# Sparse attention: VectorE's operations in another order, and a tile's rows finished by ScalarE and GpSimd

## The chip, the cores and the metric

The kernel runs on one core of a Trainium2 chip. The metric is the device time of one execution in microseconds. Three runs of the kernel before gave a median of 2178.59 us (2174.86 to 2180.11). Five engines work side by side, each with a queue of its own, and they wait for each other through semaphores: TensorE (PE, with its weight loads PEld), VectorE (DVE), ScalarE (ACT), GpSimd (POOL) and SyncE (SP, which issues DMAs).

## The reference

Two layers work on `x` of shape (2, 2048, 128). The change touches one part alone, the attention of the second layer:

```python
iq = (x @ w_iq.T + b_iq).reshape(B, S, IDX_HEADS, IDX_DIM)     # 4 heads of 64
ik = x @ w_ik.T + b_ik
iw = x @ w_iw.T + b_iw
head_scores = relu(einsum('bqhd,bkd->bhqk', iq, ik))
index_scores = einsum('bhqk,bqh->bqk', head_scores, iw)
_, top_idx = top_k(index_scores, 32)                           # 32 of 2048 keys for each query
logits = einsum('bqd,bkd->bqk', Q, K) * scale + attn_bias      # -inf where a key isn't chosen
attn_out = einsum('bqk,bkd->bqd', softmax(logits), V)
return attn_out @ w_o.T + b_o                                  # and x = x + that
```

The rest (two expert layers, a gated linear recurrence, a second kind of attention with its experts) is the same in both kernels.

## The kernel before

`attention_select` (line 2464) runs once for each of the two batches. Queries are taken in 16 tiles of 128 rows, one after the other, in a software pipeline that each engine has written out by hand as its own loop. A tile's scores are 128 x 2048. They are made in eight units of 128 x 1024: unit k belongs to index head k // 2 and to the half k % 2 of the keys.

For tile n the work is:

- PE: `score_units` (L2613), two 1024-column buffers in PSUM in turn; `take_logits` (L2619), the attention logits in four chunks of 512 columns of `p_l`; `transpose_probs` (L2627), `attend` (L2634) and `project` (L2640), which write into the same `p_l`. The output projection is in columns 128 to 255 of `p_l`, so chunk 0 of the next logits waits until it has been read (`finished`).
- ACT: `rectify` (L2691) each unit; `weigh` (L2698) units 0 to 4; `exponentials` (L2702) over 2048 columns; `keep_transposed` (L2709); `keep_output` (L2713).
- POOL: `sum_units` (L2556) adds units 0 to 4 into `score`. Units 0 to 3 of tile n + 1 wait until DVE has added the last unit of tile n; unit 4 waits for DVE's cut of tile n. Between them are small copies (`first_pair` L2536, `last_pair` L2539, `take_weights` L2542, `take_queries` L2547).
- DVE: `select` does in this order: the late units 5, 6 and 7 (L2767); 32 MAX8 over spans of 64 columns (L2789); a small reduce, four rounds of MAX8 and MATCH_REPLACE8 over 256 candidates (L2794, L2795); the reciprocal of the previous tile's row sums (L2846); one more MAX8 (L2798); `finish_rows` of the previous tile (L2852), which multiplies the projection by the reciprocal and adds `x`; a flag per row (L2801), sent by SP's DMA into one row; the cut (L2806), a mask over 2048 columns; then two `masked_logits` (L2840), first for the upper half of the columns and then for the lower, with the reduce of the flags (L2815) between them. A register load and a branch (L2821) decide whether the tile's selection is made again in full (L2827 to L2832). The last step releases ACT's exponentials (L2835).

In DVE's code `link` gives an instruction a semaphore and makes the queue wait for it at once. The order on each engine is the order of the program; there is no planner. DVE's loop holds two tiles in one pass, ACT's four, PE's one, POOL's two. One batch's next stage (`attention_project` of batch 1, or the layer behind it) starts when the last tile's rows are in `x`.

Of the kernel before, what the change touches and what calls it, by code (L numbers as in the profile page):

```python
# [6 lines left out]
P = 128  # L7
# [4 lines left out]
ALU = mybir.AluOpType  # L12
ACT = mybir.ActivationFunctionType
AX = mybir.AxisListType.X
# [2449 lines left out]
def attention_select(nc, tag, g, b, x, qt, kt, v, iqt, ikt, iw):  # L2464
# [12 lines left out]
    with Scope(nc, tag) as s:  # L2477
# [15 lines left out]
        ot = s.sb("ot", [P, P])  # L2493
        p_s = s.ps("p_s", [P, 2, HALF])
# [25 lines left out]
        finished = s.counter("finished", 1)  # L2520
        block = s.block()
# [10 lines left out]
        def _(pool):  # L2532
            pool.sem_inc(summed.sem, STEPS)

# [24 lines left out]
            def body(n, par, ahead=2):  # L2559
# [4 lines left out]
                if ahead > 0:  # L2564
                    pool.wait_ge(masked.sem, masked.free(n + 1))
                    pool.wait_ge(added.sem, added.ready(LATE * n + LATE - 1))
                    sum_units(n + 1, 1 - par, range(FREE))

                    pool.wait_ge(cut.sem, cut.ready(n))
                    sum_units(n + 1, 1 - par, range(FREE, STEPS))  # L2570
# [16 lines left out]
            body(0, 0)  # L2587
# [5 lines left out]
            body(N - 1, 1, ahead=0)  # L2593

# [86 lines left out]
        def _(act):  # L2681
            act.sem_inc(rectified.sem, 2)

# [16 lines left out]
            def exponentials(n):  # L2700
                act.wait_ge(masked.sem, masked.ready(n))
                nc.scalar.activation(prob[:, :], prob[:, :], ACT.Exp, bias=least[:, :], scale=-1.0, accum_out=total[:, :]).then_inc(exped.sem, 1)  # L2702
# [8 lines left out]
            def keep_output(n):  # L2711
                act.wait_ge(attended.sem, attended.ready(n))
                nc.scalar.activation(ot[:, :], p_l[:, 0:P], ACT.Copy).then_inc(o_kept.sem, 1)  # L2713

            def body(n, behind=True, ahead=2):
# [12 lines left out]
                if ahead > 0:  # L2728
                    rectify(n + 1, (4, 5))
                    weigh(n + 1, 2, (0,))  # L2730
                    rectify(n + 1, (6, 7))
# [19 lines left out]
            keep_output(N - 1)  # L2751

        @block.vector
        def _(dve):
            dve.sem_inc(added.sem, LATE)
            dve.sem_inc(finished.sem, 1)
# [13 lines left out]
            def select(n, par, behind=True):  # L2770
# [14 lines left out]
                dve.wait_ge(added.sem, added.ready(LATE * n + LATE - 1))  # L2785
                dve.sem_inc(vdone, 1)
                restart()
                for k in range(SPANS):
                    last = nc.vector.max(cand[:, k, :], score[:, par, :].rearrange("p (j k) -> p k j", k=SPANS)[:, k, :])  # L2789
# [8 lines left out]
                link(nc.vector.max(after[:, :], every))  # L2798
                if behind:
                    finish_rows(n - 1)  # L2800
# [5 lines left out]
                nc.vector.tensor_scalar(prob[:, :], score[:, par, :], best[:, 7:8], -MASKED, ALU.is_lt, ALU.mult).then_inc(cut.sem, 1)  # L2806
                dve.wait_ge(cut.sem, cut.ready(n))
# [4 lines left out]
                link(masked_logits(1, -NONE))  # L2812
                dve.wait_ge(flags_in, 16 * n + 16)
                dve.wait_ge(logits.sem, logits.ready(n))
                nc.vector.tensor_reduce(again[:, :], unsure_row[:, :], AX, ALU.max).then_inc(vdone, 1)  # L2815
                masked_logits(0, half_least[:, :]).then_inc(row_least.sem, 1)

                steps[0] += 1
                dve.wait_ge(vdone, steps[0])
# [14 lines left out]
                dve.wait_ge(row_least.sem, row_least.ready(n))  # L2834
# [13 lines left out]
            def finish_rows(n):  # L2848
                dve.wait_ge(inverted.sem, inverted.ready(n))
                dve.wait_ge(projected.sem, projected.ready(n))  # L2850
                rows = x[:, bass.ds(n + N * b, 1), :].rearrange("p a d -> p (a d)")
                nc.vector.scalar_tensor_tensor(rows, p_l[:, P:2 * P], inv[:, :], rows, ALU.mult, ALU.add)\  # L2852
                    .then_inc(finished.sem, 1)

# [6 lines left out]
            finish_rows(N - 1)  # L2861
# [194 lines left out]
```

## Time and profile before

| | us |
|---|---|
| median of 3 runs | 2178.59 |
| the profiled execution | 2178.87 |
| its span | 2177.1 |
| PE busy | 1566.5 (72%) |
| DVE busy | 1537.5 (71%) |
| ACT busy | 1124.0 (52%) |
| POOL busy | 934.2 (43%) |

The busy shares are means over stages that have different limits. The two calls of `attention_select` lie at about 1173 to 1547 us and 1612 to 1964 us of the span. In rows of the timeline the columns are the start in us, the duration in us, the engine, the line, the operation, output<-input, the count, and in brackets how long the engine was idle before it and who ended that. "DVEq" is DVE's queue: register, semaphore and branch instructions.

### The profile page before, as it was taken

To read this page: it belongs to the slowest core of one execution; us is meant where nothing else is said; L and a number is where in the kernel's file an instruction comes from. 1 tells how busy PE (TensorE), PEld (TensorE's weight loads), DVE (VectorE), ACT (ScalarE), POOL (GpSimd) and SP (SyncE) were. 2 spreads that over 40 slices of the span, in tenths; PEclk is the share of its full clock that TensorE was granted. 3 is DMA by queue.
4 is the path that set the end of the run, shared out by engine and by line. 5 is a ranking of instruction groups with operands and counts; after the bars stand their busy time and mean duration, and the time that the engine had idled before them with its cause. 6 is when DMAs were issued, how large, how long until landed. Compare 5 with 4: busy or idle time off the path is not lost. (4 is left out here: it accounts for less than half of the span.)

```text
span 2177.1 us, 27252 instructions
## 1 busy us (share of the span) xinstructions
PE 1566.5 (72%) x6887; PEld 1095.8 (50%) x6887; DVE 1537.5 (71%) x3991; ACT 1124.0 (52%) x1695; POOL 934.2 (43%) x772
## 2 busy tenths in 40 slices
PE   3879964848765898376547888867678888877572
PEld 3357752324522676255335666545455666654551
DVE  6227858485631686576975999899649889986778
ACT  2416643553332565224534888856248888853254
POOL 1645870140046487211114776644127666632021
PEclk9979986979677899677868999988879999988586
DMA  7322325000011332200010000000000000000001
GB/s 283 121 80 69 101 72 240 1 0 0 1 33 45 98 100 70 84 1 1 0 39 1 1 0 0 0 0 0 0 0 1 0 0 0 0 1 1 1 0 39
DMA packets 39524, 80.76 MB, mean 37 GB/s; under 512 B 13328, under 2 KB 21520, under 8 KB 38800
## 3 DMA queue, kind: packets, MB, share of 16 engines
q1 hardware_dynamic: 29072, 56.61, 7.5%
q0 software_dynamic: 9216, 19.02, 2.7%
q10 hardware_dynamic: 1152, 4.19, 0.5%
q8 instruction: 30, 0.49, 0.1%
q14 instruction: 54, 0.44, 0.1%
HBM read 39.64 MB, written 40.14 MB: 37 GB/s over the span
## 5 line engine op out<-in xcount | busy, mean ns | idle before, releaser
L2613 PE MATMUL ea_p_s<-e_ikt,ea_iqs 128*128 128x512 f32 x1024 | 298.7, 436 | 33.2 <-ACT ea_relu L2691 25.5
L2691 ACT ACTIVATE ea_relu<-ea_p_s 128x1024 f32<-128x1024 f32 x256 | 249.9, 1031 | 90.5 <-PE ea_p_s L2613 90.2
L2556 POOL TENSOR_TENSOR ea_score<-ea_relu,ea_score 128x1024 f32<-128x1024 f32 x96 | 227.9, 2390 | 90.8 <-DVE ea_prob L2806 86.4
L2613 PEld LDWEIGHTS ea_p_s<-e_ikt,ea_iqs 128*128 128x128 f32 x1024 | 193.3, 196 | 117.3 <-issue 38.9
L2556 POOL TENSOR_TENSOR ea_score<-ea_relu,e_tiebreak 128x1024 f32<-128x1024 f32 x64 | 151.2, 2381 | 101.7 <-DVE ea_score L2767 93.5
L2789 DVE MAX8 ea_cand<-ea_score 128x8 f32<-128x64 f32 x1024 | 183.1, 263 | 7.7 <-DVE ea_score L2767 7.7
L2698 ACT ACTIVATE ea_relu<-ea_relu,ea_early_weights 128x1024 f32<-128x1024 f32 x160 | 181.0, 1160 | 5.8 <-POOL ea_early_weights L2542 5.8
L2767 DVE SCALAR_TENSOR_TENSOR ea_score<-ea_relu,e_iw,ea_score 128x1024 f32<-128x1024 f32 x96 | 125.4, 1360 | 59.7 <-POOL ea_score L2556 40.3
L2619 PE MATMUL ea_p_l<-e_kt,ea_qs 128*128 128x512 f32 x256 | 128.3, 608 | 12.8 <-DVE g_x L2852 12.8
L2627 PE MATMUL ea_p_l<-g_ident,ea_prob 128*128 128x128 f32 x512 | 71.3, 299 | 81.2 <-ACT ea_prob L2702 81.2
L2634 PE MATMUL ea_p_l<-ea_probt,e_v 128*128 128x128 f32 x1024 | 124.9, 281 | 6.8 <-ACT ea_probt L2709 6.8
L2634 PEld LDWEIGHTS ea_p_l<-ea_probt,e_v 128*128 128x128 f32 x1024 | 119.7, 196 | 13.1 <-ACT ea_probt L2709 13.1
L2627 PEld LDWEIGHTS ea_p_l<-g_ident,ea_prob 128*128 128x128 f32 x512 | 63.2, 155 | 96.8 <-ACT ea_prob L2702 96.8
L2702 ACT ACTIVATE ea_prob<-ea_prob,ea_least 128x2048 f32<-128x2048 f32 x32 | 64.1, 2003 | 60.1 <-DVEq L2835 60.1
L768 POOL DMA_INDIRECT y_rows<-ce_outs,ce_name x80 | 85.7, 1071 | 21.2 <-issue 21.2
L768 POOL DMA_INDIRECT y_rows<-ae_outs,ae_name x80 | 85.6, 1070 | 21.2 <-issue 21.2
L561 POOL DMA_INDIRECT x_slots<-cx_xn,c_slot x64 | 62.1, 970 | 48.4 <-issue 48.1
L561 POOL DMA_INDIRECT x_slots<-ax_xn,a_slot x64 | 61.7, 964 | 48.9 <-SPq L55 29.7
L2619 PEld LDWEIGHTS ea_p_l<-e_kt,ea_qs 128*128 128x128 f32 x256 | 44.7, 192 | 57.1 <-DVE g_x L2852 35.2
L2709 ACT ACTIVATE ea_probt<-ea_p_l 128x1024 f32<-128x1024 f32 x64 | 62.6, 1023 | 16.6 <-PE ea_p_l L2627 13.3
L2536 POOL CAST ea_iqs<-e_iqt 128x256 fp32r (+1 forms) x32 | 29.3, 916 | 87.6 <-issue 51.0
L366 ACT ACTIVATE ce_hid<-ce_p_h,ce_bias 128x512 f32<-128x512 f32 (+1 forms) x96 | 57.2, 618 | 13.9 <-PE ce_p_h L334 12.6
(710 smaller groups left out, 4183.7 us busy)
## 6 DMA issues: line engine op xcount, KB each, us to landing
x_slots<-early_zeros SPq DMA_DIRECT2D x16, 650.0 KB, 7.5
y_rows<-early_zeros SPq DMA_DIRECT2D x16, 512.0 KB, 11.4
ae_rows<-x_slots SPq DMA_DIRECT2D x8, 650.0 KB, 5.3
ce_rows<-x_slots SPq DMA_DIRECT2D x8, 650.0 KB, 5.4
ae_weights<-w_top SPq DMA_DIRECT2D x16, 256.0 KB, 3.0
ce_weights<-w_top SPq DMA_DIRECT2D x16, 256.0 KB, 2.8
g_x<-x SPq DMA_DIRECT2D x4, 512.0 KB, 6.0
af_w1t<-w1t_top SPq DMA_DIRECT2D x1, 2048.0 KB, 8.9
```

The costliest lines, as they stand in the source:

```text
L561: pool.indirect_dma_start(g.x_slots, bass.IndirectOffsetOnAxis(ap=slot[:, k, t:t + 1], axis=0), xn[:, t, :], None).then_inc(scattered[t // ...
L768: pool.indirect_dma_start(g.y_rows, bass.IndirectOffsetOnAxis(ap=name[:, at:at + 1], axis=0), outs[:, at, :], None).then_inc(sent, 16)
L2556: nc.gpsimd.tensor_tensor(part, relu[:, k, :], part if k >= HALVES else tiebreak[:, side(k)], ALU.add)\
L2613: last = nc.tensor.matmul(p_s[:, k % 2, c * GROUP:(c + 1) * GROUP], iqs[:, h, :], ikt[:, part, at:at + GROUP], start=(part == 0), stop=(pa ...
L2619: last = nc.tensor.matmul(p_l[:, c * GROUP:(c + 1) * GROUP], qs[:, :], kt[:, c * GROUP:(c + 1) * GROUP], start=True, stop=True)
L2627: last = nc.tensor.transpose(p_l[:, k * P:(k + 1) * P], prob[:, k * P:(k + 1) * P], g.ident)
L2634: last = nc.tensor.matmul(p_l[:, 0:P], v[:, k, :], probt[:, k * P:(k + 1) * P], start=(k == 0), stop=(k == N - 1))
L2691: nc.scalar.activation(relu[:, k, :], p_s[:, k % 2, :], ACT.Relu).then_inc(rectified.sem, 1)
L2698: nc.scalar.activation(relu[:, k, :], relu[:, k, :], ACT.Copy, scale=early_weights[:, h:h + 1]).then_inc(weighed.sem, 1)
L2702: nc.scalar.activation(prob[:, :], prob[:, :], ACT.Exp, bias=least[:, :], scale=-1.0, accum_out=total[:, :]).then_inc(exped.sem, 1)
L2767: nc.vector.scalar_tensor_tensor(part, relu[:, k, :], weight(n, k // HALVES), part, ALU.mult, ALU.add)\
L2789: last = nc.vector.max(cand[:, k, :], score[:, par, :].rearrange("p (j k) -> p k j", k=SPANS)[:, k, :])
```

## The change

DVE:

- the late units no longer end in one wait. The first 16 MAX8 take the lower half of the columns and wait for unit 6; the other 16 take the upper half and wait for unit 7;
- `finish_rows` is gone from DVE;
- the cut is made in two instructions of 1024 columns, upper half first;
- the flags' reduce comes behind the first masked half without a wait of its own, and one wait ahead of the second masked half covers all three;
- after the second masked half DVE goes on without waiting for it. ACT waits for it instead (`row_least`).

ACT gets `scale_rows`, which writes `scaled = projection * reciprocal`, 128 x 128, between the weighing of unit 4 and the rectifying of unit 6. POOL gets `add_rows`, which adds `scaled` to `x`, between units 3 and 4. `finished` now comes from ACT.

```diff
+            def add_rows(n):
+                pool.wait_ge(finished.sem, finished.ready(n))
+                rows = x[:, bass.ds(n + N * b, 1), :].rearrange("p a d -> p (a d)")
+                nc.gpsimd.tensor_tensor(rows, scaled[:, :], rows, ALU.add).then_inc(rows_added.sem, 1)
...
                     sum_units(n + 1, 1 - par, range(FREE))
-
-                    pool.wait_ge(cut.sem, cut.ready(n))
+                if behind:
+                    add_rows(n - 1)
+                if ahead > 0:
+
+                    pool.wait_ge(cut.sem, cut.ready(HALVES * n + 1))
                     sum_units(n + 1, 1 - par, range(FREE, STEPS))
...
             def exponentials(n):
+                act.wait_ge(row_least.sem, row_least.ready(n))
                 act.wait_ge(masked.sem, masked.ready(n))
...
+            def scale_rows(n):
+                act.wait_ge(inverted.sem, inverted.ready(n))
+                act.wait_ge(projected.sem, projected.ready(n))
+                act.wait_ge(rows_added.sem, rows_added.free(n))
+                nc.scalar.activation(scaled[:, :], p_l[:, P:2 * P], ACT.Copy, scale=inv[:, :]).then_inc(finished.sem, 1)
...
                     rectify(n + 1, (4, 5))
                     weigh(n + 1, 2, (0,))
+                if behind:
+                    scale_rows(n - 1)
+                if ahead > 0:
                     rectify(n + 1, (6, 7))
...
                 add_late_units(n, par)
-                dve.wait_ge(added.sem, added.ready(LATE * n + LATE - 1))
-                dve.sem_inc(vdone, 1)
                 restart()
-                for k in range(SPANS):
-                    last = nc.vector.max(cand[:, k, :], score[:, par, :].rearrange("p (j k) -> p k j", k=SPANS)[:, k, :])
+                for half in range(HALVES):
+                    spans = score[:, par, side(half)].rearrange("p (j k) -> p k j", k=SPANS // HALVES)
+
+                    dve.wait_ge(added.sem, added.ready(LATE * n + LATE - HALVES + half))
+                    dve.sem_inc(vdone, 1)
+                    steps[0] += 1
+                    dve.wait_ge(vdone, steps[0])
+                    for k in range(SPANS // HALVES):
+                        last = nc.vector.max(cand[:, half * SPANS // HALVES + k, :], spans[:, k, :])
...
-                link(nc.vector.max(after[:, :], every))
-                if behind:
-                    finish_rows(n - 1)
+                nc.vector.max(after[:, :], every).then_inc(vdone, 1)
+                steps[0] += 1
+                dve.wait_ge(vdone, steps[0])
...
-                nc.vector.tensor_scalar(prob[:, :], score[:, par, :], best[:, 7:8], -MASKED, ALU.is_lt, ALU.mult).then_inc(cut.sem, 1)
-                dve.wait_ge(cut.sem, cut.ready(n))
+                for half in (1, 0):
+                    nc.vector.tensor_scalar(prob[:, side(half)], score[:, par, side(half)], best[:, 7:8], -MASKED, ALU.is_lt, ALU.mult)\
+                        .then_inc(cut.sem, 1)
+                dve.wait_ge(cut.sem, cut.ready(HALVES * n))
                 dve.wait_ge(late_logits.sem, late_logits.ready(n))
                 dve.sem_inc(vdone, 1)
                 steps[0] += 1
                 dve.wait_ge(vdone, steps[0])
-                link(masked_logits(1, -NONE))
+                masked_logits(1, -NONE).then_inc(vdone, 1)
                 dve.wait_ge(flags_in, 16 * n + 16)
+                nc.vector.tensor_reduce(again[:, :], unsure_row[:, :], AX, ALU.max).then_inc(vdone, 1)
+                dve.wait_ge(cut.sem, cut.ready(HALVES * n + 1))
                 dve.wait_ge(logits.sem, logits.ready(n))
-                nc.vector.tensor_reduce(again[:, :], unsure_row[:, :], AX, ALU.max).then_inc(vdone, 1)
+                dve.sem_inc(vdone, 1)
+                steps[0] += 3
+                dve.wait_ge(vdone, steps[0])
                 masked_logits(0, half_least[:, :]).then_inc(row_least.sem, 1)
 
-                steps[0] += 1
-                dve.wait_ge(vdone, steps[0])
                 restart()
...
-                dve.wait_ge(row_least.sem, row_least.ready(n))
                 dve.sem_inc(masked.sem, 1)
```

## Rows read from the trace of the kernel before

**Rows 1.** Windows view: us, then busy time and instructions by engine, PEclk, DMA.

```profile
1300.00:1400.00 100.00, 87.26 (x443) 62.39 (x442) 90.86 (x288) 83.67 (x90) 67.29 (x46) 1.00 0.00 0
```

**Rows 2.** Timeline of ACT: exponentials of both batches, first and last of each stretch.

```profile
1212.73 2.00 ACT L2702 ACTIVATE ea_prob<-ea_prob,ea_least 128x2048 f32<-128x2048 f32 x1
1231.75 2.00 ACT L2702 ACTIVATE ea_prob<-ea_prob,ea_least 128x2048 f32<-128x2048 f32 x1
...
1433.19 2.00 ACT L2702 ACTIVATE ea_prob<-ea_prob,ea_least 128x2048 f32<-128x2048 f32 x1 [0.40 <-DVEq L2835]
...
1496.90 1.99 ACT L2702 ACTIVATE ea_prob<-ea_prob,ea_least 128x2048 f32<-128x2048 f32 x1
...
1535.42 2.00 ACT L2702 ACTIVATE ea_prob<-ea_prob,ea_least 128x2048 f32<-128x2048 f32 x1 [9.73 <-DVEq L2835]
1650.42 2.00 ACT L2702 ACTIVATE ea_prob<-ea_prob,ea_least 128x2048 f32<-128x2048 f32 x1 [1.02 <-DVEq L2835]
...
1893.39 2.00 ACT L2702 ACTIVATE ea_prob<-ea_prob,ea_least 128x2048 f32<-128x2048 f32 x1 [0.41 <-DVEq L2835]
...
1952.93 2.00 ACT L2702 ACTIVATE ea_prob<-ea_prob,ea_least 128x2048 f32<-128x2048 f32 x1 [8.55 <-DVEq L2835]
```

**Rows 3.** Timeline of DVE over one tile, 1393 to 1418 us.

```profile
1393.26 3.81 DVE L2767 SCALAR_TENSOR_TENSOR ea_score<-ea_relu,e_iw,ea_score 128x1024 f32<-128x1024 f32 x3 [0.48 <-DVE ea_least L2840]
...
1407.91 0.35 DVE L2852 SCALAR_TENSOR_TENSOR g_x<-ea_p_l,ea_inv,g_x 128x128 f32 x1 [0.15 <-DVE ea_after L2798]
1408.18 0.21 DVE L2801 SCALAR_TENSOR_TENSOR ea_unsure<-ea_after,ea_eighth,ea_best 128x1 f32<-128x1 f32 x1
1408.31 1.28 DVE L2806 TENSOR_SCALAR ea_prob<-ea_score,ea_best 128x2048 f32<-128x2048 f32 x1
1409.81 1.22 DVE L2840 CUSTOM_DVE_ANT_0 ea_prob<-ea_prob,ea_p_l 128x1024 f32<-128x1024 f32 x1 [0.22 <-DVEq L2809]
...
1411.27 0.27 DVE L2815 TENSOR_REDUCE ea_again<-ea_unsure_row 1x1 uint32<-1x128 f32 x1 [0.23 <-DVE ea_half_least L2840]
1411.47 1.26 DVE L2840 CUSTOM_DVE_ANT_0 ea_prob<-ea_prob,ea_p_l,ea_half_least 128x1024 f32<-128x1024 f32 x1
...
1413.60 3.82 DVE L2767 SCALAR_TENSOR_TENSOR ea_score<-ea_relu,e_iw,ea_score 128x1024 f32<-128x1024 f32 x3 [0.86 <-DVE ea_least L2840]
1417.66 0.28 DVE L2789 MAX8 ea_cand<-ea_score 128x8 f32<-128x64 f32 x1 [0.24 <-DVE ea_score L2767]
```

**Rows 4.** Timeline of PE and ACT at the end of the same tile.

```profile
1406.48 1.94 ACT L2691 ACTIVATE ea_relu<-ea_p_s 128x1024 f32<-128x1024 f32 x2 [0.43 <-PE ea_p_s L2613]
...
1407.13 1.02 PE L2619 MATMUL ea_p_l<-e_kt,ea_qs 128*128 128x512 f32 x2
...
1408.32 1.13 PE L2619 MATMUL ea_p_l<-e_kt,ea_qs 128*128 128x512 f32 x2 [0.17 <-DVE g_x L2852]
...
1410.49 1.95 ACT L2691 ACTIVATE ea_relu<-ea_p_s 128x1024 f32<-128x1024 f32 x2 [2.06 <-PE ea_p_s L2613]
```

**Rows 5.** DVE's queue at L2821, all 32 tiles: duration ns min/median/max.

```profile
L2821 DVEq TENSOR_LOAD <-ea_again x32: 311/314/544, 1210.2 to 1951.8; - x32
L2821 DVEq FUSED_REGOPS  x32: 190/190/207, 1210.8 to 1952.1; - x32
```

**Rows 6.** DMAs by output: KB of each, median us to landing.

```profile
ea_unsure_row<-ea_unsure SPq DMA_DIRECT2D x32, 0.5 KB, 1.9
```

**Rows 7.** Groups by line, 800 to 1900 us: busy us, mean ns of one, idle.

```profile
L1797 POOL TENSOR_TENSOR d_z<-dq_zs,dq_shift 128x512 f32<-128x512 f32 x8 | 10.0, 1268 | 0.0
...
L2713 ACT ACTIVATE ea_ot<-ea_p_l 128x128 f32<-128x128 f32 x28 | 8.1, 288 | 5.5 <-PE ea_p_l L2634 5.5
```

**Rows 8.** Timeline of POOL in the same tile: units 2 and 3, then unit 4.

```profile
1402.15 4.72 POOL L2556 TENSOR_TENSOR ea_score<-ea_relu,ea_score 128x1024 f32<-128x1024 f32 x2 [0.18 <-ACT ea_relu L2698]
...
1409.82 2.41 POOL L2556 TENSOR_TENSOR ea_score<-ea_relu,ea_score 128x1024 f32<-128x1024 f32 x1 [2.95 <-DVE ea_prob L2806]
```

**Rows 9.** Timeline of batch 0's first tile: POOL's and DVE's units overlap.

```profile
1185.65 7.06 POOL L2556 TENSOR_TENSOR ea_score<-ea_relu,ea_score 128x1024 f32<-128x1024 f32 x3
...
1190.47 5.85 DVE L2767 SCALAR_TENSOR_TENSOR ea_score<-ea_relu,e_iw,ea_score 128x1024 f32<-128x1024 f32 x3 [19.52 <-POOL ea_score L2556]
```

More of the change, by code:

```diff
@@ L2493, in attention_select @@
         ot = s.sb("ot", [P, P])
+        scaled = s.sb("scaled", [P, D])
         p_s = s.ps("p_s", [P, 2, HALF])
@@ L2520, in attention_select @@
         finished = s.counter("finished", 1)
+        rows_added = s.counter("rows_added", 1)
         block = s.block()
@@ L2533, in _ @@
             pool.sem_inc(summed.sem, STEPS)
+            pool.sem_inc(rows_added.sem, 1)
+            def add_rows(n):
+                pool.wait_ge(finished.sem, finished.ready(n))
+                rows = x[:, bass.ds(n + N * b, 1), :].rearrange("p a d -> p (a d)")
+                nc.gpsimd.tensor_tensor(rows, scaled[:, :], rows, ALU.add).then_inc(rows_added.sem, 1)
             def first_pair(n):
@@ L2557, in sum_units, with body @@
                         .then_inc(summed.sem, 1)
-            def body(n, par, ahead=2):
+            def body(n, par, ahead=2, behind=True):
                 take_queries(n)
@@ L2586, in _ @@
             take_weights(1)
-            body(0, 0)
+            body(0, 0, behind=False)
             with pool.Fori(0, (N - 4) // 2) as i:
@@ L2593, in _ @@
             body(N - 1, 1, ahead=0)
+            add_rows(N - 1)
         @block.sync
@@ L2682, in _ @@
             act.sem_inc(rectified.sem, 2)
+            act.sem_inc(finished.sem, 1)
             def rectify(n, units):
@@ L2751, in _ @@
             keep_output(N - 1)
+            scale_rows(N - 1)
         @block.vector
@@ L2755, in _ @@
             dve.sem_inc(added.sem, LATE)
-            dve.sem_inc(finished.sem, 1)
             dve.sem_inc(masked.sem, 2)
@@ L2846, in invert_totals @@
                 nc.vector.reciprocal(inv[:, :], total[:, :]).then_inc(inverted.sem, 1)
[L2848 to L2853, printed above, removed]
             select(0, 0, behind=False)
@@ L2860, in _ @@
             invert_totals(N - 1)
-            finish_rows(N - 1)
 PACK0 = dict(wr=E, fw1=FF, fw2=FC * D, fb1=FC, fb2=1)
```

## The prediction

> **What bounds the kernel now.** The page gives only means over stages, so I went first to the windows view, cut at the attention stage. In steady tiles DVE is busy 90.9 of 100 us, PE 87.3, ACT 83.7, POOL 67.3, with TensorE's granted clock at 1.00 [rows 1]. No engine is far from full, so a gain on one can run into the next: the question is which waits end last. The exponentials mark the tiles, one each. From 1231.75 to 1433.19 us there are ten intervals in 201.44 us, 20.14 each, and from 1650.42 to 1893.39 twelve in 242.97, 20.25 each [rows 2]; I take 20.2. Before each of them ACT is idle 0.40 us and released by DVE [rows 2]. DVE's own timeline shows no idle time in a tile except its own bubbles [rows 3]. So DVE sets the period. Each pass of its loop holds a tile that ends in a bubble of 0.48 us and one with 0.86 us, the latter at the loop's back edge.
>
> The runner-up is the loop of ACT and PE: exponentials, transposes, attention, output, projection, scores, logits, scores, rectifying, exponentials. It holds a piece of DVE too. Chunk 0 of the logits started at 1408.32, when DVE's finished rows released it; chunk 1 had started at 1407.13 [rows 4]. A chunk takes PE about 0.85 us (two matmuls; the second chunk's scores follow at that distance), so without that wait chunk 0 starts at 1407.98, 0.34 earlier. In the interval of 19.97 us that ends at 1412.83 the loop of ACT and PE alone would need 19.97 - 0.40 - 0.34 = 19.2 us. The first interval of batch 0 shows it directly: 1231.75 - 1212.73 = 19.02 us, with no idle time of ACT in front of the exponentials [rows 2]. So this loop's floor A is 19.0 to 19.2, whatever DVE does.
>
> **The change part by part.** DVE's tile, from rows 3, starting at 20.2:
>
> - Finished rows leave. They cost 0.27 us (1408.18 - 1407.91) and the 0.15 idle in front, of which some 0.04 stays as the plain link: -0.38.
> - MAX8 no longer waits for unit 7: the wait for unit 6 ends while unit 7 runs. -0.24. The second half's waits run beneath the first 16 MAX8; I count 0 to 0.2 for a new bubble there, and take 0.1. The spans are 16 columns apart instead of 32; no row shows that this matters, and I take 0.
> - The cut in two halves: the wait for the upper half runs while the lower is cut, -0.22; one more instruction costs some 0.05 (MAX8, unit and cut starts follow each other within 0.05 to 0.15 of the work). Net -0.17, between -0.22 and 0.
> - Flags' reduce: 0.23 idle in front of it goes [rows 3], but now the second masked half waits until the reduce is done. Before, the reduce and the half overlapped (1411.47 - 1411.27 = 0.20 of 0.27 us); now 0.27 and a bubble of about 0.2. Net 0, within 0.2 either way. The flags' DMA lands 1.9 us after issue [rows 6]; cut and masked half take 1.28 + 1.22 = 2.5 us, so it's there, with 0.5 to spare.
> - The end of the tile: DVE no longer waits for the second masked half. Under that half's 1.26 us now run the register load (0.31), the register operations (0.19), assert and branch (some 0.1) [rows 5], about 0.75 with gaps, and then what filled the 0.48 or 0.86 us. 0.75 + 0.48 = 1.23 fits, 0.75 + 0.86 = 1.61 stands out by some 0.35. Saved: 0.48 and 0.5. If the branch costs 0.4 more than its record shows, the savings halve.
>
> DVE's new tile D = 20.2 - 0.38 - 0.24 + 0.1 - 0.17 - 0.49 = 19.0, with the bounds 18.7 and 19.5. D and A come out nearly equal. Coupled loops of equal length lose a little to each other, so I take a period of 19.15.
>
> The Trainium skill speaks against counting bubbles as gains: "VectorE: DVE Perf Modes", section "The DRAIN you can't avoid", says that leaving out semaphores between operations doesn't shorten a chain, since the pipe is emptied anyway. By that rule only the moved operation counts (rival 1). The trace half disagrees: the register work in the bubbles of 0.48 and 0.86 is not the pipe's.
>
> ACT: `scale_rows` is 128 x 128, and the copy of that shape takes 0.288 us [rows 7]. It comes where ACT is idle 0.43 us waiting for PE's scores [rows 4]. Were that cover gone, rectifying unit 6 would slip by up to 0.3; behind it ACT is idle 2.06 us again [rows 4], so PE gets nothing later. Cost 0. What it waits for is there: the projection is done before the logits, and the reciprocal is in DVE's first round. If it were late, rectifying units 6 and 7, then PE's chunk 0 and the exponentials would queue behind it.
>
> POOL: `add_rows` has two inputs of 128 columns. 512 columns take 1.27 us and 1024 take 2.36 [rows 7, 8], so about 0.3 to 0.45; I take 0.4. POOL's unit 3 ends at 1406.87 and unit 4 starts at 1409.82, 2.95 idle between [rows 8]. Hidden.
>
> A unit of DVE that meets one of POOL's stretches: three units took 5.85 us in the first tile, where POOL still ran, and 3.81 elsewhere, so one was held for 2.04 us [rows 3, 9]. Where does the change bring such meetings? The cut comes 10.6 instead of 11.2 us behind the late units, while POOL needs 4 x 2.36 + 0.4 = 9.85, and ACT's loop sets when it may start unit 2. So `add_rows` may touch the cut for up to 0.4. The tile behind the cut still fits: POOL's end is 14.3 us after the exponentials' start, cut to end of tile takes DVE 4.3, together 18.6 and below A. Then unit 4: 2.41 us and a 0.23 delay behind the cut, against 3.05 until the next late unit. It fits with 0.4 to spare.
>
> The skill has the mechanism: "SBUF — State Buffer", section "SBUF: two separate sides", describes a pair of ports that VectorE and GpSimd share, as a lock held for a whole instruction. The 2.04 us agree. It gives the slower rival its cause, not its price.
>
> Edges, from rows 2. Batch 0: the ten intervals save 10 x (20.14 - 19.15) = 9.9. 1433.19 to 1496.90 holds the tile selected again in full, all DVE, and a tile at a lower clock: DVE's 1.2 once. 1496.90 to 1535.42 are two tiles where ACT has long idled (9.73 before the last): DVE gains 1.2 in each, 2.4. The last rows now take 0.29 + 0.4 on two engines and another handover in place of 0.35: +0.4. Sum 13.1. Batch 1: the first tile 0.4; twelve intervals 12 x (20.25 - 19.15) = 13.2; the last three, 59.54 us, 3.0; the end +0.4. Sum 16.2. Together 29.3. The profiled execution took 2178.87, 0.28 above the median, so nothing is to be corrected: 2178.9 - 29.3 = 2149.6, say 2150.
>
> If A is 19.02 and DVE always faster, 23 intervals give 3 more and the edges 2: 2145. If D is 19.5: 22 x 0.35 less: 2158.
>
> **Rivals.**
>
> 1. Only the moved operation counts; the bubbles stay in another place. D = 19.8: 22 x 0.38 = 8.4, edges 2.5, ends +0.8: 2169. For it: idle time of DVE is only about 1.9 us in a tile, and new waits are added too. Against it: register work visibly fills part of it.
> 2. Slower: POOL's unit 4 still runs when DVE comes to its late units, which now come 0.5 us earlier, and DVE is held. The point is 0.4 us: if unit 4 starts that much later than counted (a late release of the cut, `add_rows` or a small copy in between), the lock is hit in each tile. Held in full it costs 2.04 against 1.05 gained: +1.0 x 26 = +26: 2205. For it: first tile [rows 9]. Against it: the POOL chain has 2.95 us of slack ahead of the cut, and a DVE that is held gives POOL its time back.
> 3. No change: ACT takes over as the bound near 20 (late `scale_rows`, queue time for its three new waits): ACT's loop would need 0.9 us more than A. 2173 to 2180. Against it: 0.43 and 2.06 idle.
>
> **How the numbers follow.** Forecast 68%, its own range 2142 to 2160. Rival 1 20% (2160 to 2172). Rival 3 5%. Rival 2 7%. A difference below 0.3% (6.5 us) can't be told from none. Faster by more 0.87, within 0.05, slower 0.08. The range reaches to rival 1: 2141 to 2170.
>
> **What would show it.** Exponentials 19.0 to 19.3 us apart, with less than 0.4 idle in front of most; MAX8 right behind the late units; no idle in front of the first masked half; the bubble behind the second masked half gone in one tile of two and about 0.35 in the other; PE's chunk 0 right behind chunk 1; POOL's `add_rows` ahead of the cut. Wrong would be: late units or cuts much longer than 1.27 us (rival 2), DVE idle 1.5 us a tile (rival 1), ACT waiting in `scale_rows` (rival 3).

## The result, and the profile after

The changed kernel took 2147.04 us (median of 4 runs, 2142.99 to 2147.40) against 2177.82 for the kernel before. The ratio is 0.9856, with a 95% interval of 0.9841 to 0.9872: 1.4% faster, 30.8 us. The forecast was 2150, 29 us less. The profiled executions took 2147.40 and 2178.87, 31.5 apart.

The first row is the page's part 1 of the kernel after, the second its windows view, which answers to [rows 1].

```profile
PE 1556.8 (73%) x6887; PEld 1095.7 (51%) x6887; DVE 1537.0 (72%) x3991; ACT 1128.7 (53%) x1727; POOL 977.5 (46%) x804
...
1300.00:1400.00 100.00, 91.53 (x467) 66.58 (x467) 96.43 (x309) 90.24 (x102) 81.28 (x53) 1.00 0.00 0
```

Every engine is busier in the steady tiles than in [rows 1]: DVE 96.4 instead of 90.9, PE 91.5 instead of 87.3, ACT 90.2 instead of 83.7. That alone doesn't say who is the bound now. DVE's 96.4 would suggest DVE, and that is wrong, as the waits show.

The exponentials on ACT, to be read beside [rows 2]:

```profile
1215.47 2.00 ACT L2716 ACTIVATE ea_prob<-ea_prob,ea_least 128x2048 f32<-128x2048 f32 x1
1234.49 2.00 ACT L2716 ACTIVATE ea_prob<-ea_prob,ea_least 128x2048 f32<-128x2048 f32 x1
1253.52 2.00 ACT L2716 ACTIVATE ea_prob<-ea_prob,ea_least 128x2048 f32<-128x2048 f32 x1
...
1462.75 2.00 ACT L2716 ACTIVATE ea_prob<-ea_prob,ea_least 128x2048 f32<-128x2048 f32 x1
1481.34 2.00 ACT L2716 ACTIVATE ea_prob<-ea_prob,ea_least 128x2048 f32<-128x2048 f32 x1 [2.75 <-DVE ea_least L2871]
1499.46 2.00 ACT L2716 ACTIVATE ea_prob<-ea_prob,ea_least 128x2048 f32<-128x2048 f32 x1 [7.24 <-DVEq L2866]
1613.68 2.00 ACT L2716 ACTIVATE ea_prob<-ea_prob,ea_least 128x2048 f32<-128x2048 f32 x1
...
1708.76 2.00 ACT L2716 ACTIVATE ea_prob<-ea_prob,ea_least 128x2048 f32<-128x2048 f32 x1
1750.13 2.00 ACT L2716 ACTIVATE ea_prob<-ea_prob,ea_least 128x2048 f32<-128x2048 f32 x1 [22.24 <-DVEq L2866]
...
1921.40 2.00 ACT L2716 ACTIVATE ea_prob<-ea_prob,ea_least 128x2048 f32<-128x2048 f32 x1 [7.14 <-DVE ea_least L2871]
```

Two things are to be seen. From 1234.49 to 1462.75 there are twelve intervals, each of 19.01 to 19.03 us, and the bracket "[0.40 <-DVEq ...]" of [rows 2] is gone: in the steady tiles ACT no longer waits for DVE. It still does in the last tiles of a batch. The 19.02 is the number of the very first interval of [rows 2]. And the tile that is selected again in full, which was in batch 0 (43.0 us, ending at 1476.19), is now in batch 1 (41.37 us, ending at 1750.13).

From the first to the last exponentials, the two batches together take 591.7 us (283.99 + 307.72) where they took 625.2 (322.69 + 302.51, from [rows 2]): 33.5 us less. The stretch from one batch to the other is 0.8 us shorter (114.22, was 115.00), and the first exponentials come 2.7 us later (1215.47, was 1212.73). That delay comes from the stages ahead of this attention, which are the same in both kernels: POOL's first `ea_iqs` starts at 1175.35, was 1172.60, and in the profiled executions of all experiments at 1168.3 to 1176.7.

DVE's tile beside [rows 3], from the timeline of 1355 to 1396 us:

```profile
1361.96 0.69 DVE L2829 SCALAR_TENSOR_TENSOR ea_unsure<-ea_after,ea_eighth,ea_best 128x1 f32<-128x1 f32 x1
1362.57 1.69 DVE L2835 TENSOR_SCALAR ea_prob<-ea_score,ea_best 128x1024 f32<-128x1024 f32 x2
1364.19 1.21 DVE L2871 CUSTOM_DVE_ANT_0 ea_prob<-ea_prob,ea_p_l 128x1024 f32<-128x1024 f32 x1
1365.33 0.27 DVE L2844 TENSOR_REDUCE ea_again<-ea_unsure_row 1x1 uint32<-1x128 f32 x1
1365.63 1.28 DVE L2871 CUSTOM_DVE_ANT_0 ea_prob<-ea_prob,ea_p_l,ea_half_least 128x1024 f32<-128x1024 f32 x1
1367.38 3.83 DVE L2790 SCALAR_TENSOR_TENSOR ea_score<-ea_relu,e_iw,ea_score 128x1024 f32<-128x1024 f32 x3 [0.46 <-POOL ea_score L2564]
1371.13 5.55 DVE L2817 MAX8 ea_cand<-ea_score 128x8 f32<-128x64 f32 x32
1376.72 0.22 DVE L2819 TENSOR_REDUCE ea_eighth<-ea_cand 128x1 f32<-128x32 f32 x1
...
1386.01 3.77 DVE L2790 SCALAR_TENSOR_TENSOR ea_score<-ea_relu,e_iw,ea_score 128x1024 f32<-128x1024 f32 x3
```

The bubbles of 0.24 ahead of MAX8, 0.22 ahead of the first masked half and 0.23 ahead of the reduce are gone. The one of 0.86 is 0.46, the one of 0.48 nothing (1386.01). The bracket names POOL, but POOL's unit 4 had ended at 1366.90; the gap comes only at the loop's back edge, so it is the queue's register work. The 0.46 is batch 0's; in batch 1 the back edge leaves a little more (the table below). The same rows also hold something new: the flag took 0.69 instead of 0.21 us in this tile, and the cut with its gap 1.62 instead of 1.50, though its own work would need 1.33.

ACT, PE and POOL of the same tile, beside [rows 4] and [rows 8]:

```profile
1357.90 4.72 POOL L2564 TENSOR_TENSOR ea_score<-ea_relu,ea_score 128x1024 f32<-128x1024 f32 x2 [0.56 <-ACT ea_relu L2711]
...
1361.66 0.41 ACT L2733 ACTIVATE ea_scaled<-ea_p_l,ea_inv 128x128 f32<-128x128 f32 x1
...
1362.25 1.94 ACT L2704 ACTIVATE ea_relu<-ea_p_s 128x1024 f32<-128x1024 f32 x2 [0.18 <-PE ea_p_s L2625]
...
1362.59 0.46 POOL L2541 TENSOR_TENSOR g_x<-ea_scaled,g_x 128x128 f32 x1
...
1362.90 1.88 PE L2631 MATMUL ea_p_l<-e_kt,ea_qs 128*128 128x512 f32 x4
...
1364.50 2.40 POOL L2564 TENSOR_TENSOR ea_score<-ea_relu,ea_score 128x1024 f32<-128x1024 f32 x1 [1.45 <-DVE ea_prob L2835]
1365.83 1.94 ACT L2704 ACTIVATE ea_relu<-ea_p_s 128x1024 f32<-128x1024 f32 x2 [1.63 <-PE ea_p_s L2625]
...
1383.52 2.41 POOL L2564 TENSOR_TENSOR ea_score<-ea_relu,ea_score 128x1024 f32<-128x1024 f32 x1 [1.45 <-DVE ea_prob L2835]
```

PE's four matmuls of chunks 1 and 0 stand in one row without a wait; in [rows 4] they were two rows with 0.17 idle between them. The scaling sits where ACT waited for PE, whose gap shrank from 0.43 to 0.18. POOL's units 2 and 3 end at 1362.62, and until then DVE's flag is held (1361.96 + 0.69 = 1362.65). Then POOL's addition runs from 1362.59 to 1363.05, just as DVE's cut starts. The flag was held like this, for over 0.1 us, in 21 of the 32 tiles, and each time it ended 0.015 to 0.022 us behind the end of one of POOL's additions: 16 times a unit, 5 times the rows. So part of DVE's 96.4 us of busy time is waiting for POOL, whose units wait for ACT: DVE's lead is spent there.

Segments of DVE's tile, from all 32 tiles of each kernel (start to start, us; the median for the first two, the mean for the next four; the last line gives the usual value of tiles without and with the loop's back edge):

| | before | after |
|---|---|---|
| first late unit to first MAX8 | 4.05 | 3.69 |
| first MAX8 to the reduce | 5.77 | 5.60 |
| last MAX8 to the flag (finished rows between them before) | 0.86 | 0.46 |
| flag to cut | 0.13 | 0.44 |
| cut to first masked half | 1.50 | 1.52 |
| first to second masked half | 1.64 | 1.44 |
| second masked half to the next late unit | 1.75 / 2.14 | 1.36 / 1.75 (batch 1: 1.87) |

### The profile page after: what moved, and what is told of

It reads as the page before. It is cut to its first block and busy times, and to the rows that moved or that the text cites. A ratio compares the mean times of both kernels' runs of the same rounds, so it can differ in the third digit from the quotient of the medians.

```text
span 2145.6 us, 27492 instructions
## 1 busy us (share of the span) xinstructions
PE 1556.8 (73%) x6887; PEld 1095.7 (51%) x6887; DVE 1537.0 (72%) x3991; ACT 1128.7 (53%) x1727; POOL 977.5 (46%) x804
## 3 DMA queue, kind: packets, MB, share of 16 engines
q0 software_dynamic: 9216, 19.02, 2.7%
## 5 line engine op out<-in xcount | busy, mean ns | idle before, releaser
L2817 DVE MAX8 ea_cand<-ea_score 128x8 f32<-128x64 f32 x1024 | 177.9, 255 | 0.0
L2790 DVE SCALAR_TENSOR_TENSOR ea_score<-ea_relu,e_iw,ea_score 128x1024 f32<-128x1024 f32 x96 | 125.0, 1355 | 48.1 <-POOL ea_score L2564 45.2
L2631 PE MATMUL ea_p_l<-e_kt,ea_qs 128*128 128x512 f32 x256 | 121.5, 599 | 0.0
L366 ACT ACTIVATE ae_hid<-ae_p_h,ae_bias 128x512 f32<-128x512 f32 (+1 forms) x96 | 57.0, 617 | 14.5 <-PE ae_p_h L334 13.4
```

Of the source, the lines that this page charges most:

```text
L2631: last = nc.tensor.matmul(p_l[:, c * GROUP:(c + 1) * GROUP], qs[:, :], kt[:, c * GROUP:(c + 1) * GROUP], start=True, stop=True)
L2790: nc.vector.scalar_tensor_tensor(part, relu[:, k, :], weight(n, k // HALVES), part, ALU.mult, ALU.add)\
L2817: last = nc.vector.max(cand[:, half * SPANS // HALVES + k, :], spans[:, k, :])
```

## The experiments

Theory: the parts of DVE's tile add up, but the loop of ACT and PE is a floor at 19.02 us that takes what is saved beyond it. Rival: the moved rows are the gain and the reordering nothing. A second question is whether POOL's holds on DVE cost time.

**The rows alone.** The kernel before, with `scale_rows` on ACT, `add_rows` on POOL and `finish_rows` gone from DVE; all else as before.

```diff
-                if behind:
-                    finish_rows(n - 1)
...
+                if behind:
+                    scale_rows(n - 1)      # ACT, ahead of rectify(n + 1, (6, 7))
...
+                if behind:
+                    add_rows(n - 1)        # POOL, behind unit 3
```

> The kernel before with the rows alone moved (ACT scales, POOL adds), VectorE's order as it was. Theory (VectorE's tile is the sum of its parts, and the ACT and PE loop is a floor at 19.02 us): 0.38 us less a tile, period 19.8, about 10 us less than before: 2168. Rival (the moved operation is the whole gain, the reordering gives nothing): as fast as the full change, 2147.

Measured: 2170.29 us, ratio 0.9963 (0.9948 to 0.9977), 8.3 less than before. The exponentials were 19.70 and 19.93 apart in batch 0, 19.57 and 19.90 in batch 1. DVE's timeline:

```profile
1383.41 0.43 DVE L2819 MAX8 ea_after<-ea_cand 128x8 f32<-128x256 f32 x1
1383.88 0.22 DVE L2820 SCALAR_TENSOR_TENSOR ea_unsure<-ea_after,ea_eighth,ea_best 128x1 f32<-128x1 f32 x1
```

0.47 between them instead of 0.86. The theory's 2168 lies within the range of the runs (2166.82 to 2172.14); the rival's 2147 doesn't.

**The order alone.** The full change with the rows put back on DVE.

```diff
-                nc.vector.max(after[:, :], every).then_inc(vdone, 1)
-                steps[0] += 1
-                dve.wait_ge(vdone, steps[0])
+                link(nc.vector.max(after[:, :], every))
+                if behind:
+                    finish_rows(n - 1)
```

> The full change with the finished rows put back on VectorE (no scaling on ACT, no addition on POOL). Theory: VectorE's tile is about 19.0 to 19.2, the exponentials 19.1 to 19.3 apart, since PE's chunk 0 again waits for VectorE: 2149 to 2155. Rival (the moved operation is the gain): 2178, as before.

Measured: 2144.36 us (2135.74 to 2149.92), ratio 0.9851 (0.9834 to 0.9868). It can't be told from the full change, and the exponentials were 19.01 to 19.04 apart there too. The rival falls: the reordering alone brings all that the full change brings. The theory had left 2 to 8 us for the rows; they bring none. DVE's timeline:

```profile
1376.14 0.35 DVE L2873 SCALAR_TENSOR_TENSOR g_x<-ea_p_l,ea_inv,g_x 128x128 f32 x1 [0.15 <-DVE ea_after L2816]
1376.40 0.21 DVE L2819 SCALAR_TENSOR_TENSOR ea_unsure<-ea_after,ea_eighth,ea_best 128x1 f32<-128x1 f32 x1
1376.53 1.41 DVE L2825 TENSOR_SCALAR ea_prob<-ea_score,ea_best 128x1024 f32<-128x1024 f32 x2
...
1376.76 1.88 PE L2625 MATMUL ea_p_l<-e_kt,ea_qs 128*128 128x512 f32 x4
```

The finished rows are there with their 0.15 idle, but DVE is done with them (1376.49) before PE starts its chunks (1376.76), which follow each other without a gap, so PE isn't held.

**The end's wait alone.**

```diff
             def exponentials(n):
+                act.wait_ge(row_least.sem, row_least.ready(n))
...
-                dve.wait_ge(row_least.sem, row_least.ready(n))
                 dve.sem_inc(masked.sem, 1)
```

> The kernel before, with one edit: ACT and not VectorE waits for the second masked half. Theory: the register load, the branch and the next tile's register work run under the masked half, and 0.48 us of 0.48 and 0.5 of 0.86 go: period 19.7, about 13 us less, 2165. Rival (the queue's work isn't hidden, or the bubble moves to the late units): 2174 to 2178.

Measured: 2172.04 us, ratio 0.9969 (0.9955 to 0.9983), 6.6 less: half of what was expected, and between theory and rival. DVE's timeline:

```profile
1393.57 1.26 DVE L2840 CUSTOM_DVE_ANT_0 ea_prob<-ea_prob,ea_p_l,ea_half_least 128x1024 f32<-128x1024 f32 x1
...
1395.06 3.81 DVE L2768 SCALAR_TENSOR_TENSOR ea_score<-ea_relu,e_iw,ea_score 128x1024 f32<-128x1024 f32 x3 [0.21 <-issue]
```

and the register load in DVE's queue, from the view of its line:

```profile
L2822 DVEq TENSOR_LOAD <-ea_again x1: 312/312/312, 1393.8 to 1393.8; - x1
```

1.49 from the masked half to the late unit, where it was 1.75; 1.87 instead of 2.14 at the back edge (1.92 in batch 1): 0.27 at most. The queue's work isn't all hidden: the load starts 0.2 us behind the masked half (in all 32 tiles), and the register work behind it runs past the half's 1.26 us. In the code the load comes behind the wait for the flags' reduce, which here overlaps the start of the masked half. In the full change the reduce is over before the half starts, the load mostly starts 0.1 behind it, and the same segment is 1.36 and 1.75.

**MAX8 in halves, and its layout alone.** First the two halves with their own waits, then the same spans behind the one wait of before. The lines are those of the second run; in the first each half waits for its own unit, 6 or 7, ahead of its MAX8, and the wait ahead of the loop is gone.

```diff
+                for half in range(2):
+                    spans = score[:, par, side(half)].rearrange("p (j k) -> p k j", k=SPANS // 2)
+                    for k in range(SPANS // 2):
+                        last = nc.vector.max(cand[:, half * SPANS // 2 + k, :], spans[:, k, :])
```

> The kernel before, with MAX8 in two halves alone (each half waits for its own late unit; the spans lie 16 columns apart instead of 32). Theory (the parts of VectorE's tile add up): late unit to MAX8 0.33 us shorter and the 32 MAX8 0.2 shorter, period 19.65, 22 x 0.5 = 11 to 12 us less: 2166. Rival (only the bubble goes): 0.24 to 0.33, 2171. In both the tile that is selected again in full moves from batch 0 to batch 1, as in the full change.

> The kernel before, with the 32 spans laid out as in the full change (16 in each half of the columns, 16 columns apart) but all MAX8 behind one wait as before. Theory (the distance of a span's columns sets MAX8's pace): MAX8 173 ns apart instead of 180, 0.2 us a tile, 4 to 5 us less: 2174. Rival (the pace came from what else ran, not the layout): MAX8 as before, 2178. The tile that is selected again moves to batch 1 in both.

Measured: 2163.30 us, ratio 0.9936 (0.9920 to 0.9953), for the halves, and 2174.43, ratio 0.9980 (0.9968 to 0.9993), for the layout alone. Timeline of the halves' run:

```profile
1372.39 3.82 DVE L2767 SCALAR_TENSOR_TENSOR ea_score<-ea_relu,e_iw,ea_score 128x1024 f32<-128x1024 f32 x3 [0.87 <-DVE ea_least L2845]
1376.13 5.59 DVE L2794 MAX8 ea_cand<-ea_score 128x8 f32<-128x64 f32 x32
```

and of the layout's run:

```profile
1377.10 5.61 DVE L2791 MAX8 ea_cand<-ea_score 128x8 f32<-128x64 f32 x32 [0.24 <-DVE ea_score L2767]
1382.74 0.21 DVE L2793 TENSOR_REDUCE ea_eighth<-ea_cand 128x1 f32<-128x32 f32 x1
```

First MAX8 to the reduce takes 5.64 us with the new layout and 5.77 with the old (medians of 32 tiles): the layout is worth 0.13 us a tile, the split of the wait 0.31. The halves' run gained 15.7 us where the theory had 12. In the profiled execution 14.8 lie between the first and last exponentials of the two batches, and the stretch from one batch to the other is 3.6 shorter as well (see the next run). In both runs the tile selected again had moved to batch 1, so it is the layout that moves it: by the code, a row is flagged when the eighth best score of one of its spans, or the next best score left, is as high as the 32nd best, and that depends on how its best keys fall into spans.

**The middle alone.** The cut in two halves, and one wait for cut, first masked half and flags.

```diff
+                for half in (1, 0):
+                    nc.vector.tensor_scalar(prob[:, side(half)], score[:, par, side(half)], best[:, 7:8], -MASKED, ALU.is_lt, ALU.mult)\
+                        .then_inc(cut.sem, 1)
...
+                masked_logits(1, -NONE).then_inc(vdone, 1)
+                dve.wait_ge(flags_in, 16 * n + 16)
+                nc.vector.tensor_reduce(again[:, :], unsure_row[:, :], AX, ALU.max).then_inc(vdone, 1)
```

> The kernel before, with the middle alone changed: the cut in two halves, and the flags' reduce with one wait for all ahead of the second masked half. Theory: cut to first masked half 0.17 shorter, first to second masked half 0.22 shorter, and the register load starts with the second half: 0.4 us a tile, 9 us less: 2169. Rival (what I predicted for this part, 0.17 alone): 2174.

Measured: 2163.36 us, ratio 0.9935 (0.9918 to 0.9951), 15.6 less and more than the theory's 9. Groups by line of 1230 to 1420 us, DVE:

```profile
L2844 DVE CUSTOM_DVE_ANT_0 ea_prob<-ea_prob,ea_p_l,ea_half_least 128x1024 f32<-128x1024 f32 x10 | 12.8, 1280 | 0.4
...
L2844 DVE CUSTOM_DVE_ANT_0 ea_prob<-ea_prob,ea_p_l 128x1024 f32<-128x1024 f32 x10 | 12.2, 1216 | 0.0
```

No idle time ahead of the first masked half (before: 2.0 to 2.2 us in ten tiles). Cut to first half 1.33 instead of 1.50, first to second half 1.44 instead of 1.64: together 0.37. The steady intervals were 19.60 and 19.98, that is 0.38 less; over 22 of them 8.4 us. With the tiles at the edges the two batches are 12.9 us shorter. Another 3.5 us lie between them (111.51 instead of 115.00), and that isn't the edit. Windows of work there in which no line was changed, from the first `e_ikt` of batch 1's projections to POOL's first `ea_iqs`, before and in this run:

```profile
1567.31:1610.71 43.40, 33.41 (x133) 25.23 (x131) 30.07 (x46) 12.28 (x19) 1.57 (x3) 0.84 0.00 1
```

```profile
1565.13:1603.67 38.54, 28.52 (x135) 21.25 (x133) 29.89 (x46) 12.27 (x19) 1.56 (x3) 0.94 0.00 1
```

The third number from the end is TensorE's granted clock, 0.84 and 0.94 of full speed: more of this stretch ran at 2.4 instead of 1.2 GHz, and it was 4.9 us shorter. Why the clock was granted otherwise there I don't know.

The four parts alone gained 8.3 + 6.6 + 15.7 + 15.6 = 46 us, together they gained 31. Counted between the first and last exponentials of the batches, where the clock of the stage between them plays no part, it is 11.3 + 6.8 + 14.8 + 12.9 = 45.8 against 33.5. The missing 12.3 us are what the floor takes: DVE's own tile would be 18.5 us (worked out in the next section), and 23 intervals of 19.02 - 18.5 are 12 us. The difference isn't lost in one part but stands as DVE's lead over ACT.

**Moving the floor.** In the full change, ACT copies the attention's output two instructions earlier.

```diff
                     rectify(n + 1, (2, 3))
-                    weigh(n + 1, 1)
                 if behind:
                     keep_output(n - 1)
                 if ahead > 0:
+                    weigh(n + 1, 1)
                     rectify(n + 1, (4, 5))
```

> The full change, with ACT's copy of the attention output moved ahead of the weighing of units 2 and 3, about 1.9 us earlier on ACT. Theory (after the change the loop of ACT and PE is the bound): PE's projection and all behind it come about 0.6 us earlier, the period falls from 19.02 to about 18.4 or to VectorE's own tile, 12 us less than the full change: 2135. Rival (VectorE, held by POOL's lock, is the bound at 19.0): no change, 2147.

Measured: 2144.01 us (2142.97 to 2147.60), ratio 0.9843 (0.9827 to 0.9860). By medians that can't be told from the full change, but the timeline of ACT shows who is the bound:

```profile
1366.81 2.01 ACT L2716 ACTIVATE ea_prob<-ea_prob,ea_least 128x2048 f32<-128x2048 f32 x1 [0.29 <-DVE ea_least L2871]
...
1375.04 0.28 ACT L2727 ACTIVATE ea_ot<-ea_p_l 128x128 f32<-128x128 f32 x1 [0.15 <-PE ea_p_l L2646]
```

The output is copied 8.2 us behind the exponentials instead of 10.0, the intervals are 18.82 and 18.96, and ACT waits for DVE again. So ACT's order did set the 19.02, and the next bound lies only 0.13 below it. My theory's 18.4 missed that: DVE was held by POOL, as the next runs show.

**POOL's addition out of the way.** It comes one tile later, behind unit 0. First in the full change, then together with the early output.

```diff
-                    sum_units(n + 1, 1 - par, range(FREE))
+                    sum_units(n + 1, 1 - par, range(1))
                 if behind:
-                    add_rows(n - 1)
+                    add_rows(n - 2)
                 if ahead > 0:
+                    sum_units(n + 1, 1 - par, range(1, FREE))
```

> The full change, with POOL's addition of the rows a tile later, behind unit 0; the output is copied where it was. Theory (ACT and PE are the bound at 19.02, the hold of the cut by POOL is hidden): the cut is back to 1.33 us, the exponentials stay 19.02 apart, 2147. Rival (the hold costs time in the full change): 0.3 us a tile, 2140.

> The run with the output copied early, and POOL's addition of the rows taken out of the way of the cut: it comes a tile later, behind unit 0, where POOL is idle. With the output early, exponentials were 18.82 and 18.96 apart and ACT idle 0.29 and 0.42 before them. Theory (VectorE is the bound there, held 0.3 at the cut and up to 0.25 at the flags by POOL's addition): the cut is 1.33 us to the first masked half again, period 18.4 to 18.6, 8 to 10 us less than with the output early alone: 2135. Rival (the hold isn't the addition but the queue of units 2 and 3): no change, 2144.

Measured: 2147.23 us, ratio 0.9867 (0.9850 to 0.9883), and 2137.79 (2136.06 to 2139.95), ratio 0.9813 (0.9797 to 0.9829). The cut's row in the groups of 1230 to 1420 us, first of the full change, then with the late addition:

```profile
L2835 DVE TENSOR_SCALAR ea_prob<-ea_score,ea_best 128x1024 f32<-128x1024 f32 x21 | 17.9, 892 | 0.0
```

```profile
L2839 DVE TENSOR_SCALAR ea_prob<-ea_score,ea_best 128x1024 f32<-128x1024 f32 x20 | 14.0, 741 | 0.0
```

The hold of the cut is gone (892 to 741 ns), and the exponentials are still 19.02 apart. But the run didn't take DVE's holds away: with the rows added earlier, POOL's units end later, and the flag is held longer instead.

```profile
1357.15 1.01 DVE L2833 SCALAR_TENSOR_TENSOR ea_unsure<-ea_after,ea_eighth,ea_best 128x1 f32<-128x1 f32 x1
```

From the flag to the first masked half it is 2.00 us in the steady tiles of batch 0 of the full change and 2.02 here. So the run agrees with a floor that lets DVE arrive early and be held, but it doesn't test what the holds cost. With the early output that test is there (1.86 us without the late addition, 1.60 with it):

```profile
1344.99 2.00 ACT L2720 ACTIVATE ea_prob<-ea_prob,ea_least 128x2048 f32<-128x2048 f32 x1 [0.20 <-DVE ea_least L2875]
...
1351.26 0.45 POOL L2541 TENSOR_TENSOR g_x<-ea_scaled,g_x 128x128 f32 x1
...
1363.54 2.01 ACT L2720 ACTIVATE ea_prob<-ea_prob,ea_least 128x2048 f32<-128x2048 f32 x1
```

Intervals of 18.55 and 18.75, and ACT waits for DVE only at every other tile: the two loops are level. The mean interval fell by 0.24 us, the two segments by 0.26. This is the fastest version with the whole computation, 9 us below the full change, with ranges that don't meet.

**The moved rows, with the floor down.** The order alone, with the early output.

> VectorE's new order with the finished rows kept on VectorE, and the output copied early on ACT. Theory (with ACT's and PE's loop out of the way the moved rows are worth their 0.36 us again, and VectorE's tile with them is 18.5 + 0.4): exponentials 18.9 to 19.0 apart, 2141 to 2144, 4 to 6 slower than the run with the late addition. Rival (the moved rows are worth nothing there either): 2138.

Measured: 2140.93 us (2136.68 to 2145.02), ratio 0.9842 (0.9818 to 0.9867), intervals of 18.64 and 19.13, 18.9 on average against 18.65. The means differ by 0.24 us a tile, some 5 us, and the medians by 3.1. The traces speak for the theory; the medians alone don't separate it from the rival, as the four runs lie in two pairs, at 2137 and at 2145.

**The tile that is selected again.** The full change with the branch never taken, so that the flagged tile keeps its first selection.

```diff
-                with dve.If(dve.value_load(again[0:1, 0:1], min_val=0, max_val=1) != 0):
+                with dve.If(dve.value_load(again[0:1, 0:1], min_val=0, max_val=2) == 2):
```

> The full change, with the branch into the full selection never taken: the one tile whose rows are flagged keeps its first selection. Theory: the interval of 41.37 us becomes 19.02 and the one behind it, at a lower clock, 20.71 becomes 19.02: 24 us less, 2123. Rival (the late start of the tiles behind it is made up elsewhere): less than 20.

Measured: 2121.84 us (2116.18 to 2125.11), ratio 0.9754 (0.9734 to 0.9773), 25.2 us below the full change; between first and last exponentials of the batches the traces differ by 24.0. One flagged tile costs some 80% of what the whole change brings.

**A longer loop.** On the fastest version, DVE's loop over four tiles instead of two.

```diff
             select(0, 0, behind=False)
-            with dve.Fori(0, (N - 2) // 2) as i:
-                select(2 * i + 1, 1)
-                select(2 * i + 2, 0)
+            select(1, 1)
+            select(2, 0)
+            with dve.Fori(0, (N - 4) // 4) as i:
+                for k in range(4):
+                    select(4 * i + k + 3, 1 - k % 2)
```

> The run with the output early and the late addition, and VectorE's loop written out over four tiles instead of two, so that its back edge comes half as often. There the tiles were 18.55 and 18.75 apart, 0.46 idle of VectorE at the back edge. Theory (VectorE is the bound only in the longer tile): half of the longer tiles shrink to 18.55, 0.05 a tile, 1 to 2 us less: 2136. Rival (the register work of the late units stays whatever the loop's length): no change, 2138.

Measured: 2149.15 us, ratio 0.9875 (0.9857 to 0.9894): 11 us slower than the version it was built on. Both theories missed. DVE's timeline at a back edge, and then the queue of instructions in the DMA view, first with the loop of four, then of two:

```profile
1325.37 0.08 DVE L2875 DVE_READ_ACCUMULATOR2_ANT ea_least<- 128x1 f32 x1
1328.60 3.68 DVE L2794 SCALAR_TENSOR_TENSOR ea_score<-ea_relu,e_iw,ea_score 128x1024 f32<-128x1024 f32 x3 [3.15 <-issue]
...
q14 instruction: 80, 0.66, 0.1%
```

```profile
q14 instruction: 54, 0.44, 0.1%
```

and, in the loop of four, the DMA view of 1325.37 to 1328.60 us alone:

```profile
q14 instruction: 1, 0.01, 1.0%
```

DVE stands still for 3.15 us at the back edge and waits for no engine. Over the whole program 26 more instruction packets are moved, and the only DMA packet in this gap is one of them; the gaps of this kind at 1403 and 1827 us hold one each too. In the loop of two no instruction packet moves from 1255 to 1455 us. The loop of four has four such back edges, two in each batch, and its two batches take 10.1 us longer from first to last exponentials (594.0, was 584.0), most of the 11. That DVE is waiting for its code there is the reading that fits these rows; I made no run with a loop of another length to show it. Away from the back edges most intervals are 18.55, as expected.

## Why the prediction was right, and where its steps missed

The time came out 3 us below the forecast, inside the forecast's own range. The floor carried the number, not the sum of DVE's tile. And part of the closeness is luck: from the first exponentials to the last the change brought 34.3 us (33.5 in the batches, 0.8 between them) where the sum had 29.3, and the profiled execution lost 2.7 of that ahead of the attention, where nothing was changed. The 34.3 is what the prediction gave for "A is 19.02 and DVE always faster": 5 us more than its sum.

- **DVE is the bound before, with A just below.** Right. All four parts shortened the period when made alone, and A was read off the first interval (19.02) to within the trace's last digit. I then took 19.15 instead of 19.02, for loops of equal length; 0.13 in 23 intervals is 3 us, and the edges gave 2 more than counted (the last three intervals of batch 1 alone 4.1 where I had 3.0).
- **D = 19.0, bounds 18.7 to 19.5.** Wrong, by half a microsecond and out of its bounds. Without POOL's holds the tile is 3.72 + 5.60 + 4.24 + 0.46 + 0.14 + 1.33 + 1.44 + 1.56 = 18.5 (the segments in their order, means of steady tiles; the flag and the cut are taken where POOL doesn't hold them). No trace shows that tile whole; the nearest is the run with early output and late addition, 18.65. Term by term, forecast and measured: finished rows 0.38, 0.39; MAX8's wait 0.24 less 0.1 for a new bubble, 0.33 with no new bubble; the layout of the spans 0, 0.13 to 0.17; the cut 0.17, 0.17; the flags' reduce 0, 0.19; the end 0.49, 0.39. The errors nearly all went the same way, and only the floor kept them out of the result. For the reduce I had misread a row: 1411.47 - 1411.27 is the step from start to start, so only 0.07 of its 0.27 us ran beside the masked half, and the bubble of 0.2 that I put behind it never came (1365.33 to 1365.63, 0.30 from start to start).
- **The end of the tile.** I counted 0.75 us of branch and load, all hidden. In the tile without a back edge nothing is left of the bubble, as forecast, but 0.46 stay at the back edge where I had 0.35. My 0.75 + 0.48 = 1.23 left out that the load can start only 0.1 to 0.2 us behind the half: the segment is 1.36 in the full change and 1.49 when the wait alone is moved. So the gain isn't the wait's alone: by itself it brought 0.27.
- **The moved rows.** Hidden on ACT and POOL, as forecast (0.41 and 0.46 us, where I had 0.29 and 0.4). That they would bring 0.38 a tile in the sum was right only for the kernel before; with the new order and ACT's order as it was they bring nothing, since DVE is ahead of ACT anyway. I had D and A nearly equal and didn't draw that conclusion.
- **POOL and the cut.** `add_rows` ends 14.4 us behind the exponentials (forecast 14.3) and holds the cut for 0.3 (forecast up to 0.4). Not forecast: POOL's units hold the flag's small operation too, 0.69 instead of 0.21 us in the tile shown. The Trainium skill, "SBUF — State Buffer", section "SBUF: two separate sides", puts VectorE operations with two SBUF inputs under the same lock; the flag has two, and the trace agrees.
- **Rival 2** was closer than it looked. POOL's unit 4 ended at 1385.93 and DVE's late unit began at 1386.01: 0.08 to spare, where I had 0.4. I had counted 3.05 us from the end of the cut to the next late unit; in the tile without a back edge it is 2.72 (1383.29, the end of the cut, to 1386.01).
- **Rival 1**, by which bubbles stay whatever the waits, is wrong for this kernel: the reordering alone, which leaves all operations on DVE and adds one, brought the whole 1.5%. Splitting the waits gave 0.31 us a tile at the late units and 0.17 at the cut, and merging them 0.19 at the reduce.
- **The tile selected again.** I booked it in batch 0 as a fixed thing. The new spans moved it to batch 1, and could have made it two or none, at 25 us each. I had seen the layout change and priced only MAX8's pace. This was the largest risk in the forecast, and its range didn't hold it; that both kernels have one such tile is chance.

## What to carry to other kernels

When the savings on the bounding engine take it below the next loop's length, stop adding: the time is the next loop's. Here it could be read off one interval of the old trace, the first, in which nothing waited for the bounding engine. A part that gains alone can be worth nothing beside the others, so test each part by leaving it out as well as by doing it alone. And when an edit changes what data-dependent code sees, price the branch first. An engine that is busy 96% of the time need not be the bound: some of that time can be waiting inside an instruction.

## What wasn't expected of the hardware

- MAX8 over 64 columns that lie 16 apart runs a little faster than 32 apart: 5.64 against 5.77 us for 32 of them, from the first one's start to the next operation.
- A 128 x 1 operation on DVE took 0.69 instead of 0.21 us while POOL's 128 x 1024 addition ended. Over the 32 tiles it took up to 1.4 us, and when held it always ended about 0.02 us behind one of POOL's additions.
- DVE's loop over four tiles of `select` instead of two stood still for 3.15 us at a back edge, with 26 more instruction packets in the trace and one of them in that gap.
